# Graph layers and a log-domain product: four moves between the queues of one core

### What does this kernel compute?

```python
def _L0_gnn_ref(x, edge_index, edge_type, W_rel, W_root, bias):     # 6250 nodes, 256 wide, 200000 edges, 8 types, 3 layers
    src, dst = (edge_index[0], edge_index[1])                         # sorted by dst
    for l in range(n_layers):
        xr = jnp.einsum('nd,rde->rne', x, W_rel[l])
        msg = xr[edge_type, src]
        agg = jax.ops.segment_sum(msg, dst, num_segments=x.shape[0])
        x = jax.nn.relu(agg + x @ W_root[l] + bias[l])
    return x

def _L0_ffn_ref(x, weight, bias):                                    # K = N = 256
    ...
    acc = jnp.einsum('mk,nk->mn', jnp.exp(log_x - mx), jnp.exp(log_w - mw))
    log_out = jnp.log(acc) + mx + mw.T
    out_sign = jnp.sign(jnp.einsum('mk,nk->mn', x_sign, w_sign))
    out = out_sign * jnp.exp(log_out) + bias
    ...

x = x + _L0_gnn_ref(_layernorm(x, axis=-1), edge_index, edge_type_8, ...)
x = x + _L0_ffn_ref(_layernorm(x, axis=-1)[None], ...)[0]
```

### What does the change do?

- The figures of the groups (`meta`, `place`, `tile_end`) are stored to memory and loaded back on SyncE's queue, ahead of the weights of layer 0, not on GpSimd's.
- The weights of layers 1 and 2 are loaded once the last tile of the layer before is stored.
- ScalarE zeroes `agg` at the start of each group (once `out_ready` tells that the products of the group before are done), not at its end; so at the end of a tile the relu, or in layer 2 the tail of the tile, comes ahead of it. The wait for a tile's store moves from behind the store to ahead of the next relu.
- A gather whose 128 edges reach past the last edge is cut to the edges that exist, at least 2.

```diff
@@ -272,6 +272,16 @@
             for c, (lo, hi) in enumerate(x_chunks):
                 sp.wait_ge(xn_ready, hi)
                 sp.dma_start(tables[0][lo * P:hi * P, :].rearrange("(t p) d -> p t d", p=P), x_in[:, lo:hi, :]).then_inc(first_stored, 16)
+            sp.wait_ge(meta_ready, 1)
+            sp.dma_start(meta_dram, g_meta[:, :]).then_inc(meta_stored, 16)
+            sp.dma_start(place_dram, g_place[:, :]).then_inc(meta_stored, 16)
+            sp.wait_ge(meta_stored, 16 * 2)
+            sp.dma_start(meta_row[:, :], meta_dram.rearrange("g m -> (g m)").unsqueeze(0)).then_inc(meta_loaded, 16)
+            sp.dma_start(place_bc[:, :, :], place_dram.unsqueeze(0).to_broadcast([P, GROUPS, 3])).then_inc(place_loaded, 16)
+            sp.wait_ge(ends_ready, 1)
+            sp.dma_start(end_dram, tile_i[:, :]).then_inc(ends_stored, 16)
+            sp.wait_ge(ends_stored, 16)
+            sp.dma_start(end_row[0:1, 1:TILES + 1], end_dram.rearrange("t o -> (t o)").unsqueeze(0)).then_inc(ends_loaded, 16)
 
             sp.wait_ge(turned, 10)
             load_weights(0)
@@ -280,7 +290,7 @@
                 if layer == 0:
                     sp.wait_ge(first_stored, 16 * XCHUNKS)
                 else:
-                    sp.wait_ge(stored, 16 * TILES * layer)
+                    sp.wait_ge(stored, 16 * TILES * layer + 16)
 
                 def load_tile(g, tile):
                     sp.wait_ge(xT_ps_ready, layer * GROUPS + g + 1)
@@ -292,7 +302,8 @@
                 with sp.Fori(TILES, GROUPS) as g:
                     load_tile(g, TILES - 1)
                 if layer < L - 1:
-                    sp.wait_ge(out_ready, (layer + 1) * GROUPS)
+                    sp.wait_ge(out_ready, (layer + 1) * GROUPS + 1)
+                    sp.wait_ge(stored, 16 * TILES * (layer + 1) + 16)
                     load_weights(layer + 1)
             sp.wait_ge(out_stored, 16 * TILES)
 
@@ -335,23 +346,13 @@
             pool.wait_ge(span_stored, 16 * 2)
             for m in range(2):
                 pool.dma_start(span9[:, m, :], span_dram[m, 0:TRIPLES].rearrange("(g k) -> g k", k=TPG)).then_inc(span_loaded, 16)
-            pool.wait_ge(meta_ready, 1)
-            pool.dma_start(meta_dram, g_meta[:, :]).then_inc(meta_stored, 16)
-            pool.dma_start(place_dram, g_place[:, :]).then_inc(meta_stored, 16)
-            pool.wait_ge(meta_stored, 16 * 2)
-            pool.dma_start(meta_row[:, :], meta_dram.rearrange("g m -> (g m)").unsqueeze(0)).then_inc(meta_loaded, 16)
-            pool.dma_start(place_bc[:, :, :], place_dram.unsqueeze(0).to_broadcast([P, GROUPS, 3])).then_inc(place_loaded, 16)
-            pool.wait_ge(ends_ready, 1)
-            pool.dma_start(end_dram, tile_i[:, :]).then_inc(ends_stored, 16)
-            pool.wait_ge(ends_stored, 16)
-            pool.dma_start(end_row[0:1, 1:TILES + 1], end_dram.rearrange("t o -> (t o)").unsqueeze(0)).then_inc(ends_loaded, 16)
 
             pool.wait_ge(idx_ready, 1)
             for layer in range(L):
                 if layer == 0:
                     pool.wait_ge(first_stored, 16 * XCHUNKS)
                 else:
-                    pool.wait_ge(stored, 16 * TILES * layer)
+                    pool.wait_ge(stored, 16 * TILES * layer + 16)
                 for g in range(GROUPS):
                     for k in range(TPG):
                         n = layer * TRIPLES + g * TPG + k
@@ -359,14 +360,17 @@
                             pool.wait_ge(onehot_ready, n - TPG + 1 + AHEAD)
                         for j in range(CH):
                             s = (k * CH + j) * D
+
+                            n_rows = max(2, min(P, E - ((g * TPG + k) * CH + j) * P))
                             pool.indirect_dma_start(
-                                rows[:, s:s + D], None, tables[layer % 2],
-                                bass.IndirectOffsetOnAxis(ap=idx[:, g * TPG + k, j:j + 1], axis=0),
+                                rows[0:n_rows, s:s + D], None, tables[layer % 2],
+                                bass.IndirectOffsetOnAxis(ap=idx[0:n_rows, g * TPG + k, j:j + 1], axis=0),
                             ).then_inc(gathered[k], 16)
 
         @block.tensor
         def _(pe):
             pe.sem_inc(xT_ps_ready, 1)
+            pe.sem_inc(out_ready, 1)
             extras = pe.alloc_register("pe_extras")
             pe.reg_mov(extras, 0)
 
@@ -493,6 +497,7 @@
             def sums_of(t):
                 return acc[:, ds(t, 1), :].rearrange("p o d -> p (o d)")
 
+            act.sem_inc(stored, 16)
             act.wait_ge(w_transposed, 1)
             for m in range(KH):
                 nc.scalar.copy(wT[:, :, m * P:(m + 1) * P], banks[m][:, 0:D].rearrange("p (h n) -> p h n", h=KH))
@@ -530,13 +535,14 @@
 
             def group(layer, g):
                 gg = g + layer * GROUPS
-                act.wait_ge(xT_ps_ready, gg + 2)
-                act.sem_inc(act_mark, 1)
-                nc.scalar.copy(xT[:, :, :], xT_ps).then_inc(xT_ready, 1)
+
                 act.wait_ge(out_ready, gg + 1)
                 act.sem_inc(act_mark, 1)
                 nc.scalar.copy(agg[:, :, :, :].rearrange("p h r s -> p (h r s)"),
                                zero_col[:, :].to_broadcast([P, KH * R * SLOTS])).then_inc(agg_zeroed, 1)
+                act.wait_ge(xT_ps_ready, gg + 2)
+                act.sem_inc(act_mark, 1)
+                nc.scalar.copy(xT[:, :, :], xT_ps).then_inc(xT_ready, 1)
 
             def groups_of(layer, t):
                 first = act.value_load(end_row[0:1, ds(t, 1)], min_val=0, max_val=GROUPS)
@@ -551,14 +557,14 @@
                     done = t + layer * TILES
                     end = groups_of(layer, t)
                     act.wait_ge(group_done, end + (layer * GROUPS + 1))
+
+                    act.wait_ge(stored, done * 16 + 16)
                     act.sem_inc(act_mark, 1)
                     nc.scalar.activation(new_x[:, :], sums_of(t), ACT.Relu).then_inc(fin_ready, 1)
                     act.wait_ge(fin_ready, done + 1)
                     act.sem_inc(act_mark, 1)
                     nc.scalar.copy(sums_of(t), bias_bc[:, layer + 1, :]).then_inc(acc_set, 1)
                     act.dma_start(tables[(layer + 1) % 2][ds(t * P, P), :], new_x[:, :]).then_inc(stored, 16)
-                    act.wait_ge(stored, done * 16 + 16)
-                    act.sem_inc(act_mark, 1)
 
             act.dma_start(xres[:, :], x[0:P, :]).then_inc(x_res_loaded, 16)
             with act.Fori(0, TILES) as t:
@@ -606,7 +612,6 @@
             nc.vector.memset(eps_col[:, :], LN_EPS)
             nc.vector.memset(zero_col[:, :], 0.0)
             nc.vector.memset(end_row[0:1, 0:1], 0)
-            nc.vector.memset(agg[:, :, :, :], 0.0).then_inc(agg_zeroed, 1)
             dve.sem_inc(agg_added, 3)
             dve.sem_inc(root_used, 1)
             dve.sem_inc(group_done, 1)
@@ -781,7 +786,7 @@
                 dve.wait_ge(group_done, gg + 1)
                 dve.sem_inc(dve_mark, 1)
                 nc.vector.tensor_tensor(sums_of(root), root_ps, sums_of(root), ALU.add).then_inc(root_used, 1)
-                dve.wait_ge(out_ready, gg + 1)
+                dve.wait_ge(out_ready, gg + 2)
                 dve.wait_ge(root_used, gg + 2)
                 dve.sem_inc(dve_mark, 1)
                 nc.vector.scalar_tensor_tensor(sums_of(first), out_ps, in_first[:, ds(g, 1)], sums_of(first), ALU.mult, ALU.add)
```

### Where does the old version spend its time?

How to read it: one execution, slowest core, us unless ns; L and a number is a source line. 1 busy time by engine, 2 the same in 40 slices (tenths; PEclk the granted TensorE clock), 3 DMA queues, 4 the chain that set the end, 5 groups by cost and what they waited for, 6 DMA issues and landing times.

```text
span 6076.1 us, 92029 instructions
## 1 busy us (share of the span) xinstructions
PE 4325.0 (71%) x25951; PEld 3874.8 (64%) x25952; DVE 1955.6 (32%) x4692; ACT 634.1 (10%) x866; POOL 4486.2 (74%) x4734
## 2 busy tenths in 40 slices
PE   3776676677677667767767776767777777777776
PEld 3666666666666566666666666656666666666666
DVE  4222222222222222222222222223434334344433
ACT  3000001010101000010000000001111111111111
POOL 4777777777777677777777777767777777777775
PEclk9889889988988888898898899888888888888888
DMA  6333333333333333333333333333334344333433
GB/s 171 111 112 111 113 111 112 110 113 111 112 111 111 112 112 111 111 112 111 111 111 111 112 111 113 111 114 113 115 112 116 113 114 115 114 114 114 115 112 89
DMA packets 301255, 688.40 MB, mean 113 GB/s; under 512 B 81897, under 2 KB 150718, under 8 KB 301198
## 3 DMA queue, kind: packets, MB, share of 16 engines
q0 software_dynamic: 225840, 616.18, 35.5%
q1 hardware_dynamic: 47098, 45.91, 2.6%
q10 hardware_dynamic: 28260, 25.77, 1.3%
HBM read 661.86 MB, written 25.68 MB: 113 GB/s over the span
## 4 chain that ended last, share of the span: by engine, by line
PE 58%; issue 21%; DVEq 12%; DVE 7%; ACT 1%; DMA 1%; POOL 0%; SPq 0%; ACTq 0%; POOLq 0%
PE bank L378 31%; PE bank L432 21%; PE bank L424 3%; DVEq L760 2%; PE bank L485 2%; DVEq L763 2%; DVE onehot L708 2%; DVEq L764 2%; DVEq L765 2%; DVEq L793 1%; DVEq L792 1%; PE bank L404 1%; DVE acc L788 1%; PE bank L481 1%; DVEq L795 1%
## 5 line engine op out<-in xcount | busy, mean ns | idle before, releaser
L362 POOL DMA_INDIRECT rows<-node_table,idx x4698 | 4472.1, 952 | 1481.3 <-issue 1393.4
L378 PE MATMUL bank<-onehot,rows 128*128 128x128 f32 x18792 | 2697.8, 307 | 1325.8 <-issue 809.1
L378 PEld LDWEIGHTS bank<-onehot,rows 128*128 128x128 f32 x18792 | 2556.7, 219 | 1471.9 <-issue 1464.9
L774 DVE TENSOR_TENSOR agg<-bank,agg 128x256 f32 x1566 | 661.7, 423 | 2567.1 <-PE bank L378 2028.9
L432 PE MATMUL bank<-wrel,agg 128*128 128x256 f32 x5568 | 1251.6, 383 | 104.6 <-issue 103.7
L432 PEld LDWEIGHTS bank<-wrel,agg 128*128 128x128 f32 x5568 | 1049.9, 191 | 313.8 <-issue 176.9
L708 DVE TENSOR_TENSOR onehot<-bank,key 128x384 f32<-128x384 f32 x1569 | 865.9, 552 | 1.3 <-issue 1.3
L538 ACT COPY agg<-zero_col 128x2304 f32<-128x2304 f32 x174 | 367.3, 2111 | 3400.5 <-PE bank L432 3400.5
L787 DVE SCALAR_TENSOR_TENSOR acc<-bank,in_first,acc 128x256 f32 x174 | 84.2, 484 | 1257.8 <-PE bank L432 1257.8
L535 ACT COPY xT<-bank 128x256 f32<-128x256 f32 x174 | 64.8, 373 | 1695.8 <-PE bank L404 1695.8
L424 PE MATMUL bank<-wroot,xT 128*128 128x256 f32 x696 | 216.8, 442 | 0.0
(11 more groups left out here) (136 smaller groups left out, 657.1 us busy)
## 6 DMA issues: line engine op xcount, KB each, us to landing
rows<-node_table,idx POOLq DMA_INDIRECT x4698, 2.7
x_tile<-node_table SPq DMA_DIRECT2D x174, 128.0 KB, 2.1
node_table<-new_x ACTq DMA_DIRECT2D x98, 128.0 KB, 2.1
x_in<-in_x_dram SPq DMA_DIRECT2D x8, 768.0 KB, 11.0
wrel<-in_L_gnn_W_rel_dram SPq DMA_DIRECT2D x6, 1024.0 KB, 8.0
xres<-in_x_dram ACTq DMA_DIRECT2D x48, 128.0 KB
out_dram<-res ACTq DMA_DIRECT2D x48, 128.0 KB
node_table<-x_in SPq DMA_DIRECT2D x7, 768.0 KB, 3.7
```

The costliest lines, as they stand in the source:

```text
L362: pool.indirect_dma_start(rows[:, s:s + D], None, tables[layer % 2], bass.IndirectOffsetOnAxis(ap=idx[:, g * TPG + k, j:j + 1], axis=0),). ...
L378: last = nc.tensor.matmul(to[:, h, :], rows[:, s:s + P], hot[:, j, :], start=(j == 0), stop=(j == CH - 1))
L774: nc.vector.tensor_tensor(window, seg[k % 3].rearrange("p h (r w) -> p h r w", r=R), window, ALU.add).then_inc(agg_added, 1)
```

### How fast was the old version?

| | |
|---|---|
| median of 3 runs | 6075.52 us |
| the profiled execution: its time, its span | 6077.9 us, 6076.1 us |
| mean granted TensorE clock | 0.882 |
| busy share: TensorE matmul, weight load | 71%, 64% |
| busy share: VectorE, ScalarE, GpSimd | 32%, 10%, 74% |
| gathers, L362 | 4698, 952 ns each on GpSimd; idle before them 1481.3 us, of it 1393.4 us issue |
| zeroing of `agg`, L538 | 174, 2111 ns each |
| store of a node tile, issue to landing | 2.1 us median |
| load of half the relation weights, issue to landing | 8.0 us median |
| ScalarE's sequencer behind the xres issue of one tile of layer 2 | L542 begins at 6000.5 us, L545 at 6001.8 us |

### What was expected?

GpSimd's gathers were taken to bound the first two layers, the serial chain at tile ends the last. The sum was 6075.5 - 29 (gains) + 118 (late zeroing) = 6165 us, range 6140 to 6185.

### Faster or slower?

New time over old: 1.0247, so slower.

The changed kernel takes 6226.32 us (median of 8 runs, 6220.77 to 6229.18) for 6075.54 us of before beside it (8 runs): 1.0247 times as long, 95% interval 1.0236 to 1.0258, or 150.8 us more.

A forecast was written before the change was run, and what follows sets the result against it.

The forecast's parts named there:

- Direction and place: In the last layer the consumer is already slower than the gathers, so later zeroing slows the kernel; chance of slower 0.93.
- the buffer of rows was full already: Last layer, at 6003.38: the one-hot after a tile-end addition releases the gather queue, as the rows buffer is full.
- Size of the wait: Last layer, tile end: ScalarE zeroes until about 6004.1, so VectorE's first addition, at 6001.60 before, moves some 2.5 us.
- the serial chain grows to 37.8: Last layer: first addition to next tile's first addition grows from 35.25 to 37.8 us; 48 tile ends, 122 us, say 118.
- Gains: Start 16.7 us, layer boundaries about 4.6 us twice, short tail gathers an estimated 3 us; together 29 us.
- the 3 us expected from the short gathers: Gathers at the tail of the edges, cut short, were estimated to give 3 us.
- Sum: Whole kernel: 6075.5 us less 29 us gained plus 118 us lost in the last layer makes 6165 us.

### Why was the prediction wrong?

The main cause of the measured outcome, 6226.3 us for 6075.5 us: in the last layer the zeroing of the group's sums (2.11 us on ScalarE) now comes behind the whole tail of the tile, the wait for its output store included. VectorE's first addition waits for it 8.36 us instead of 5.33 us, at 48 tile ends; TensorE idles meanwhile (3.78 us at the tile above), its granted clock is 0.66 for 1.00 over the next 24 products, and in the end the gathers stand still too (4.10 us behind the next addition). With that move alone, put into the old kernel, the last layer took 2216.9 us, nearly as with the whole change (2218.3), for 2017.3 us, and the kernel 6268.6 us. With that move alone taken out of the change the last layer took 2017.0 us and the kernel 6040.0 us.

- **Direction and place: right.** It was forecast that the last layer is the one with no room, as a tile took 35.25 us where 27 gathers take 33.8, and that the delay comes out in the time. It did: tiles of one group grew from 35.22 to 39.58 us in the mean, and tiles of two groups, where the gathers might have caught up, from 63.55 to 66.69 us. One reading under it was too strong, that the buffer of rows was full already: in the last layer before the change the gathers stood still beyond their usual 0.30 us for 7.7 us in all, and the gather read for it had waited just the usual 0.30 us. Changed, it is 190.5 us.
- **Size of the wait: a little small.** The step was that ScalarE zeroes until 6004.1 us, and that VectorE's addition moves by some 2.5 us. It counted ScalarE's bookkeeping behind the load of the residual tile well (about 2.5 us from the load's issue to the zeroing, 2.57 us in the trace), but let VectorE add at the moment when the zeroing ends. The trace has 0.54 us between them (6037.06 to 6037.60). The wait grew by 3.03 us (5.33 to 8.36). Times 48 the difference is some 23 us.
- **The step that failed: "the serial chain grows to 37.8".** The forecast added the longer wait to the 35.25 us of the chain and took the rest of it as it was, with nothing for TensorE's clock. It was not as before: TensorE idled 3.78 us at such a place for 0.75 us before, and the products behind it ran at a granted clock of 0.66 for 1.00, so 24 of them took 4.25 us for 2.92, and first addition to relation products 12.83 us for 11.20. The tile took 39.46 us for 35.25: 1.63 us more up to the relation products, 2.96 us more of waiting at its end (8.28 for 5.32), and about 0.4 us less between them, probably because ScalarE no longer zeroes ahead of the tail. That the slow products come from the clock, and the clock from the idle time, was shown by giving TensorE ten useless matmuls there: with the wait for the zeroing unchanged (8.47 us) TensorE idled 1.32 us, the products were back at 2.92 us and a clock of 1.00, the last layer fell by 57.6 us and the kernel to 6180.3 us. In the changed kernel the granted clock was back at 0.97 in the stretch after the slow products. The kernel before could have told it: in layer 0, behind 3.48 us of idle TensorE, the same 24 products took 4.51 us at a clock of 0.63, and so it was, at 4.1 us or more, behind 70 of 96 idle times of 3.4 to 3.7 us in its first two layers.
- **Gains: forecast too small.** 29 us were forecast, 40.5 us came in the profiled run: 17.2 at the start (16.7 forecast), 5.2 to 5.4 at each boundary (4.6), and 6.4 and 6.3 us in the gathers of the first two layers. No run shows the 3 us expected from the short gathers at the end of the edges, which were the author's estimate: in the first two layers these gathers take 0.86 to 0.92 us for 0.95 and so save some 0.3 us a layer. What shortened was every gather by a little, median 949 to 946 ns; why was not shown. With the zeroing alone moved the two layers' gathers took 1964.2 and 1965.2 us for 1966.3 and 1966.0, so most of it belongs to other parts of the change.
- **Sum.** Forecast -29 + 118 = +89 us; in the profiled run -40.5 + 201.0 = +160.5 us; by the medians +150.8. The forecast of the last layer was low by 83 us in that run: about 58 of clock and about 23 of the handover from ScalarE to VectorE. By the medians the useless matmuls brought 46.0 us and not 57.6.

Most of the loss hangs on the wait for the output store. When ScalarE's wait for it was moved behind the zeroing, with the zeroing left in its new place, the kernel took 6076.7 us: 149.6 us back for one wait of about 2.1 us a tile, as TensorE's idle time fell to 1.0 to 2.7 us and the products were at a granted clock of 1.00 at 45 of 48 tile ends. The last layer still took 2058.5 us for 2017.3, with the wait for the zeroing 0.90 us longer than before.

### What carries over to other kernels?

When a short operation is moved from the end of one round to the start of the next, list all that its engine does in between in every stage, waits for stores above all: here "behind the relu" was also "behind the output store", and moving a 2.11 us copy on an engine busy for 10% of the time cost 201 us in the profiled run. Do the clearing as soon as the last reader is done (6040.0 us here, for 6226.3 with the clearing late), and put waits that only protect a buffer just ahead of its next write (149.6 us here, for the wait for the output store). When a wait on TensorE is lengthened, price the matmuls behind it at the lower clock that the trace shows (here 24 products in 4.25 us at 0.66, for 2.92 us at 1.00); ask of the trace what clock such stretches have after a longer idle time, in other stages of the same kernel too.

### What did the runs show of the hardware?

- More work made the kernel faster: 10 fp32 matmuls (20 passes, 2.40 us) in a 3.8 us hole turned 24 passes of 4.25 us into 2.92 us (granted clock 0.66 and 1.00), and the kernel was 46.0 us faster by the medians.
- An idle time of 2.5 to 2.6 us in that place went either way: products at 2.92 us behind 2.54 us and even behind 2.65 us, at 4.14 us behind 2.60 us. Idle times of 3.4 to 3.7 us in the first two layers of the kernel before did too: 2.92 us behind 26 of them, 4.1 to 5.5 us behind 70. With the ten matmuls in the place it was 4.54 us behind 1.84 us and 2.92 us behind 2.75 us. So it is not the length of the hole alone that decides here; what decides was not tried.
- GpSimd's time for an indirect gather hardly depended on its rows in the first two layers of the changed kernel: 0.95 us (median) for 128, 0.91 to 0.92 us for 64, 0.86 to 0.90 us for 2.
- 2.25 MB of weights loaded beside a 128 KB store held its landing back: the next layer's gather went 6.1 us after the store's issue, and 2.0 us with the weights behind it. With the zeroing alone moved and the weights still beside the store it went 6.0 us after it; with the weights behind and the zeroing in its old place, 2.0 us.
